# A graph-attention layer: gate bias added by TensorE, gate finished on ScalarE, one subtraction moved to GpSimd

## What was changed

- The gate's bias is split into three bfloat16 rows at the start, and one more product per graph (ones times these rows) adds it in ps_g. GpSimd's addition of the bias row goes.
- ScalarE takes tanh straight from PSUM, with scale 0.5/64, and later does 0.5 t + 0.5 with a Copy in the place where tanh was.
- The blend becomes out = (x + h) + (e - h - 1) g: VectorE's ELU step stands now ahead of hT_lo; GpSimd does e - h; VectorE does (e - h - 1) g ahead of the division and the last sum behind it.
- The clip of the table's r columns and its mask are one operation instead of two.

```diff
 # GpSimd, slot k
-                if live(n - 1):
-                    rl = (k - 1) % RING
-                    pool.wait_ge(q_ready, n)
-                    pool.tensor_tensor(gate[:, rl, :], gate[:, rl, :], Hb[:, :], ALU.add).then_inc(qb_ready, 1)
...
+                if live(c):
+                    pool.wait_ge(elu_ready, c + 1)
+                    pool.tensor_tensor(f1[:, pc, :], f1[:, pc, :], h[:, rc, :], ALU.subtract).then_inc(diff_ready, 1)
 # ScalarE
-                    act.wait_ge(qb_ready, k + 1)
-                    act.activation(gate[:, k % RING, :], gate[:, k % RING, :], ACT.Tanh, scale=0.5)\
+                    act.wait_ge(q_ready, k + 1)
+                    act.activation(gate[:, k % RING, :], gate[:, k % RING, :], ACT.Copy, bias=0.5, scale=0.5)\
                         .then_inc(gate_ready, 1)
...
-                    act.mul(gate[:, r0, :], ps_g[:, 0:D], 1.0 / WS).then_inc(q_ready, 1)
+                    act.activation(gate[:, r0, :], ps_g[:, 0:D], ACT.Tanh, scale=0.5 / WS).then_inc(q_ready, 1)
 # VectorE
+            def elu(k):
+                dve.wait_ge(ef_ready, c + 1)
+                dve.scalar_tensor_tensor(out=f1[:, pc, :], in0=ef[:, pc, :], scalar=1.0, in1=f1[:, pc, :],
+                                         op0=ALU.min, op1=ALU.max).then_inc(elu_ready, 1)
+            def finish(k):
+                dve.wait_ge(gated, c + 1)
+                dve.wait_ge(xh_ready, c + 1)
+                need(dve, stored[k // DG % 2], (k // RING) * 16)
+                dve.tensor_tensor(o_sb[:, rc, :], f1[:, pc, :], xh[:, rc, :], ALU.add).then_inc(o_ready, 1)
+            def apply_gate(k):
+                dve.wait_ge(diff_ready, c + 1)
+                dve.wait_ge(gate_ready, c + 1)
+                dve.scalar_tensor_tensor(out=f1[:, pc, :], in0=f1[:, pc, :], scalar=1.0, in1=gate[:, rc, :],
+                                         op0=ALU.subtract, op1=ALU.mult).then_inc(gated, 1)
...
-                    dve.tensor_scalar(r, r, CAP, None, ALU.min).then_inc(r_capped, 1)
-                    dve.wait_ge(r_capped, q + 1)
                     dve.scalar_tensor_tensor(out=r, in0=ind, scalar=0.0, in1=r, op0=ALU.is_equal,
-                                             op1=ALU.mult).then_inc(r_ready, 1)
+                                             op1=ALU.min).then_inc(r_ready, 1)
...
                 if live(m):
                     weigh(km, 2)
                     weigh(km, 3)
+                if live(c):
+                    elu(c)
                 if live(n1):
                     ...   # hT_lo
-                if live(c):
-                    mix(km - 1, 0)
                 if not live(n):
                     first_weights(km + 1)
-                if live(c):
-                    mix(km - 1, 1)
                 ...       # bn_aggr
-                if live(c):
-                    mix(km - 1, 2)
                 ...       # adj_m in even slots
                 if live(c):
-                    mix(km - 1, 3)
+                    apply_gate(c)
                 if live(n) and live(m):
                     divide(km)
+                if live(c):
+                    finish(c)
                 if live(n):
                     first_weights(km + 1)
 # TensorE
                     for c in range(KC):
-                        last = pe.matmul(g, lo[c], W_hi[:, 1, c, :], start=False, stop=(c == KC - 1))
-                    last.then_inc(gate_made, 1)
+                        pe.matmul(g, lo[c], W_hi[:, 1, c, :], start=False, stop=False)
+                    if n == 0:
+                        pe.wait_ge(bias_tab_here, 3 * 16)
+                    pe.matmul(g, ones_bf[:, :], bias_tab[:, :], start=False, stop=True).then_inc(gate_made, 1)
```

More of the change, by code:

```diff
@@ L50 @@
 EXW = NK + 1
+BR = P
+BC = D // BR
 W_, Q_, R_, U_ = (slice(i * H, (i + 1) * H) for i in range(4))
 WS = 64.0
-CAP = 1e13
 DEG = -200.0
@@ L85, in build @@
         shifts_tab = sb("shifts_tab", [P, NK], BF16)
-        Hb = sb("Hb", [P, D])
+        bias = sb("bias", [BR, BC])
+        bias_rest = sb("bias_rest", [BR, BC])
+        bias_part = sb("bias_part", [BR, 3, BC], BF16)
+        bias_tab = sb("bias_tab", [P, D], BF16)
         b1 = sb("b1", [P, D])
@@ L143, in build @@
         b_here = sem("b_here")
+        b1_ready = sem("b1_ready")
+        bias_here = sem("bias_here")
+        bias_tab_here = sem("bias_tab_here")
         proj_here = sem("proj_here")
@@ L151, in build @@
         shifts_split = sem("shifts_split")
-        b1_ready = sem("b1_ready")
+        bias_step = sem("bias_step")
         parts_ready = sem("parts_ready")
         q_ready = sem("q_ready")
-        qb_ready = sem("qb_ready")
         fb_ready = sem("fb_ready")
@@ L180, in build @@
         adj_ready = sem("adj_ready")
-        r_capped = sem("r_capped")
         r_ready = sem("r_ready")
@@ L192, in build @@
         ef_ready = sem("ef_ready")
-        mix_step = sem("mix_step")
+        elu_ready = sem("elu_ready")
+        diff_ready = sem("diff_ready")
+        gated = sem("gated")
         o_ready = sem("o_ready")
@@ L253, in _ @@
             sp.dma_start(adj_in[:, 0:DG, :], a_v[0]).then_inc(adj_here[0], 16)
-            for row, v in ((Hb, H_b), (b1, b_heads)):
-                sp.dma_start(row[:, :], v.rearrange("(o d) -> o d", o=1).broadcast_to((P, D))).then_inc(b_here, 16)
             sp.wait_ge(shifts_split, 1)
             sp.dma_start(shifts_tab[0:3, :], shifts_part[:, :, :]).then_inc(shifts_here, 16)
+            sp.wait_ge(bias_step, 5)
+            for j in range(3):
+                sp.dma_start(bias_tab[j:j + 1, :], bias_part[:, j, :]).then_inc(bias_tab_here, 16)
+            sp.dma_start(b1[:, :], b_heads.rearrange("(o d) -> o d", o=1).broadcast_to((P, D))).then_inc(b_here, 16)
             load(1, 1, 2 * DG)
@@ L283, in _, with setup_bias @@
             pool.tensor_copy(ident_bf[:, :], ident[:, :]).then_inc(idents, 1)
[L285 to L291, removed]
+            def setup_bias():
+                pool.wait_ge(bias_here, 16)
+                pool.tensor_scalar(bias[:, :], bias[:, :], WS, None, ALU.mult)\
+                    .then_inc(bias_step, 1)
+                pool.wait_ge(bias_step, 1)
+                pool.tensor_copy(bias_part[:, 0, :], bias[:, :]).then_inc(bias_step, 1)
+                pool.wait_ge(bias_step, 2)
+                pool.tensor_tensor(bias_rest[:, :], bias[:, :], bias_part[:, 0, :], ALU.subtract)\
+                    .then_inc(bias_step, 1)
+                pool.wait_ge(bias_step, 3)
+                pool.tensor_copy(bias_part[:, 1, :], bias_rest[:, :]).then_inc(bias_step, 1)
+                pool.wait_ge(bias_step, 4)
+                pool.tensor_tensor(bias_part[:, 2, :], bias_rest[:, :], bias_part[:, 1, :], ALU.subtract)\
+                    .then_inc(bias_step, 1)
             def slot(k):
@@ L296, in slot @@
                 r2, r3 = (k + 2) % RING, (k + 3) % RING
+                c = n - LAG - 1
+                rc, pc = c % RING, c % 2
                 if live(n - 1):
@@ L368, in table_parts, with setup_b1 @@
                 pool.sem_inc(parts_ready, 1)
-            every_slot(slot, {1: setup_rows, LAG: setup_b1})
+            def setup_b1():
+                pool.wait_ge(b1_ready, 1)
+            every_slot(slot, {-2: setup_bias, LAG: setup_b1})
         @block.scalar
@@ L407, in slot @@
                     act.wait_ge(norm_ready, n2 + 1)
-                    need(act, mix_step, (n2 - RING) * 3 + 2)
+                    need(act, diff_ready, n2 + 1 - RING)
                     need(act, xh_ready, n2 + 1 - RING)
@@ L438, in slot @@
                     act.wait_ge(gate_made, n + 1)
-                    need(act, mix_step, (n - RING) * 3 + 3)
-                    act.mul(gate[:, r0, :], ps_g[:, 0:D], 1.0 / WS).then_inc(q_ready, 1)
+                    need(act, gated, n + 1 - RING)
+                    act.activation(gate[:, r0, :], ps_g[:, 0:D], ACT.Tanh, scale=0.5 / WS).then_inc(q_ready, 1)
                     act.wait_ge(sd_made, n + 1)
@@ L450, in slot @@
                     act.activation(ef[:, p, :], f1[:, p, :], ACT.Exp, bias=minus_one[:, :]).then_inc(ef_ready, 1)
+            act.dma_start(bias[:, :], H_b.rearrange("(p c) -> p c", c=BC)).then_inc(bias_here, 16)
             act.dma_start(dst_row[:, :], w_dst.rearrange("a e o -> o (a e)")).then_inc(rows_here, 16)
@@ L478, in _ @@
             dve.memset(shifts_tab[:, :], 0.0)
+            dve.memset(bias_tab[:, :], 0.0)
             dve.memset(ones_bf[:, :], 1.0)
@@ L553, in divide @@
                     ALU.mult).then_inc(f_ready, 1)
-            def mix(k, step):
-                c, rc, pc = k, k % RING, k % 2
[L558 to L579, removed]
@@ new lines, in elu @@
+            def elu(k):
+                c, pc = k, k % 2
+                dve.wait_ge(ef_ready, c + 1)
+                dve.scalar_tensor_tensor(out=f1[:, pc, :], in0=ef[:, pc, :], scalar=1.0, in1=f1[:, pc, :],
```

(9 more changed lines are left out.)

## The computation

```python
h = jnp.maximum(_layernorm(x, axis=-1), 0.0)
# the layer, with feat_in = h
hh = jnp.einsum('bnd,ade->bane', feat_in, W)
th = jnp.tanh(hh)
attn = einsum(th, w_src) + swapaxes(einsum(th, w_dst), 2, 3)
attn = jnp.where(attn >= 0, attn, 0.2 * attn)
attn = jnp.where(~adj[:, None], -999.0, attn)
attn = softmax(attn, axis=-1)
feat_out = jnp.einsum('banm,bame->bane', attn, hh) + b
feat_out = elu(concat_heads(feat_out))
gate = sigmoid(feat_in @ H_w.T + H_b)
y = gate * feat_out + (1.0 - gate) * feat_in
out = x + y
```

## The kernel as it stood

| what | before |
|---|---|
| time, median of 3 runs | 506.47 us (506.38 to 506.78) |
| the profiled execution: its time, its span | 506.02 us, 504.1 us |
| TensorE products busy (share of the span) | 474.9 us (94%) |
| VectorE busy | 468.1 us (93%) |
| ScalarE busy | 316.7 us (63%) |
| GpSimd busy | 371.8 us (74%) |
| chain that ended last: VectorE, issue, TensorE | 54%, 22%, 17% |

### Profiler output for the unedited kernel

One profiled execution on the slowest core, in us unless ns is written; L12 is line 12 of the kernel. 1 busy time (PEld: TensorE's weight loads), 2 busy tenths in 40 slices (PEclk: granted clock), 3 DMA queues, 4 the chain that ended last, 5 costly groups with the idle time before them and its releaser, 6 DMA issues.

```text
span 504.1 us, 12996 instructions
## 1 busy us (share of the span) xinstructions
PE 474.9 (94%) x4074; PEld 383.0 (76%) x4074; DVE 468.1 (93%) x1032; ACT 316.7 (63%) x904; POOL 371.8 (74%) x776
## 2 busy tenths in 40 slices
PE   4989999999999999999999999999999999999983
PEld 2658877887778788778878877887787788778863
DVE  6447999999999999999999999999999999999876
ACT  4476766766676677667667766766776676667520
POOL 3677788787778878777887787778778777876511
PEclk9799999999999999999999999999999999999998
DMA  8020212040121204012120402212040221001021
GB/s 238 26 67 1 69 64 70 2 131 3 62 70 65 70 1 131 3 62 69 65 69 2 133 1 66 68 64 68 4 129 3 68 65 64 2 11 56 1 78 49
DMA packets 27371, 28.62 MB, mean 57 GB/s; under 512 B 9895, under 2 KB 27304, under 8 KB 27304
## 3 DMA queue, kind: packets, MB, share of 16 engines
q1 hardware_dynamic: 26502, 27.79, 17.5%
q10 hardware_dynamic: 802, 0.00, 0.1%
HBM read 15.21 MB, written 12.58 MB: 55 GB/s over the span
## 4 chain that ended last, share of the span: by engine, by line
DVE 54%; issue 22%; PE 17%; ACT 2%; POOL 2%; DMA 1%; DVEq 1%; POOLq 0%; SPq 0%; ACTq 0%
DVE Ew L534 17%; DVE ex L599 6%; PE ps_m L834 6%; DVE f L561 5%; DVE hT_lo L628 5%; DVE bn L620 5%; DVE f L550 3%; DVE f L572 3%; PE ps_o L712 3%; DVE uhv L608 3%; DVE adj_m L648 2%; DVE mv L639 2%; DVE rden L546 1%; DMA x_in<-x 1%; ACT ex L445 1%
## 5 line engine op out<-in xcount | busy, mean ns | idle before, releaser
L712 PEld LDWEIGHTS ps_o<-uhv,Ew 128*128 128x128 f32 x1536 | 235.6, 195 | 2.2 <-issue 2.1
L712 PE MATMUL ps_o<-uhv,Ew 128*128 128x33 f32 x1536 | 231.0, 235 | 0.8 <-DVE f L550 0.8
L534 DVE SCALAR_TENSOR_TENSOR Ew<-ps_X,adj_m 128x384 f32<-128x384 f32 x256 | 129.6, 548 | 5.5 <-PE ps_X L688 5.3
L450 ACT ACTIVATE ef<-f,minus_one 128x384 f32<-128x384 f32 x64 | 39.4, 615 | 89.6 <-POOL f L338 89.3
L338 POOL TENSOR_TENSOR f<-f,b 128x384 f32<-128x384 f32 x64 | 65.0, 1016 | 22.3 <-DVE f L550 22.2
L323 POOL TENSOR_SCALAR veps<-mv 128x1 f32<-128x1 f32 x64 | 30.0, 469 | 68.8 <-DVE mv L639 68.5
L310 POOL TENSOR_TENSOR gate<-gate,Hb 128x384 f32<-128x384 f32 x64 | 75.1, 1173 | 5.7 <-ACT h L411 5.0
L333 POOL TENSOR_TENSOR xh<-x_in,h 128x384 f32<-128x384 f32 x64 | 64.2, 1003 | 3.8 <-ACT h L411 3.6
L834 PEld LDWEIGHTS ps_m<-proj,thT 128*128 128x128 f32 x384 | 47.9, 191 | 21.9 <-issue 15.0
L755 PE MATMUL ps_hv<-W_hi,hT_hi 128*128 128x384 f16 x192 | 62.3, 325 | 1.8 <-DVE W_lo L665 1.8
L739 PE MATMUL ps_g<-W_hi,hT_hi 128*128 128x384 f16 x192 | 63.5, 331 | 0.0
(11 more groups left out here) (92 smaller groups left out, 1099.0 us busy)
## 6 DMA issues: line engine op xcount, KB each, us to landing
x_in<-x SPq DMA_DIRECT2D x15, 768.0 KB, 5.1
out<-o_sb SPq DMA_DIRECT2D x15, 768.0 KB, 3.6
adj_in<-adjT SPq DMA_DIRECT2D x16, 64.0 KB, 4.9
out<-o_sb SPq DMA_DIRECT2D x4, 192.0 KB, 1.9
W_sb<-W SPq DMA_DIRECT2D x1, 576.0 KB, 4.6
x_in<-x SPq DMA_DIRECT2D x1, 576.0 KB, 6.1
W_sb<-HwT SPq DMA_DIRECT2D x1, 576.0 KB, 7.5
x_in<-x SPq DMA_DIRECT2D x1, 192.0 KB, 2.6
```

The lines of the kernel that those rows point to most:

```text
L534: dve.scalar_tensor_tensor(out=Ew[:, u, :].rearrange("p (a i) -> p a i", a=UG), in0=ps_X[u % 2][:, 0:UG * P].rearrange("p (a i) -> p a i", ...
L712: last = pe.matmul(ps_o[:, cols], Ew[:, u, pos * P:(pos + 1) * P], uhv[:, k % RING, cols], start=True, stop=True)
```

## Forecast, written ahead of the run

TensorE was taken to set the pace, VectorE close behind. Mask wait -9, product +11, order +3 to +10, some 4 back from small waits: about 3 us more, 509 us, 8 times in 10 between 498 and 519.

## Measured

The kernel now needs 3.5% more time.

The changed kernel takes 523.88 us (median of 4 runs, 523.53 to 525.91) against 506.43 us before: a ratio of 1.0352, 95% interval 1.0325 to 1.0379. It is 17.5 us slower. The profiled execution has a span of 522.1 us against 504.1 us, 18.0 us more.

A forecast was written before the change was run, and what follows sets the result against it.

The forecast's parts named there:

- the order: VectorE's first ELU step, some 0.55 us, ahead of hT_lo against 0.46 us of slack: TensorE's transposes slip, +3 to +10 us.
- a last sum that may meet GpSimd's residual sum: VectorE's last sum, now after the division, may run into GpSimd's residual sum; no size given.
- The product: One added TensorE product of 384 columns per slot, 0.17 us each, 64 of them on the path: +11 us.
- The mask wait: TensorE's wait for VectorE's mask tile before the score products, 0.29 us per pair over 32 pairs, goes: -9 us.
- The 4 us of small waits: Some 4 us come back from small waits, not named one by one.
- The clip: VectorE's merged clip still meets GpSimd's sum, so only some 0.2 us per pair is saved.
- GpSimd's subtraction: Moving it saves VectorE 0.6 to 1.2 us a slot, but the gate product then waits 1.00 us for GpSimd.
- The strongest other side: VectorE loses 2 us per pair, nearly all TensorE waits (19 us) vanish, less 11 us of products: 498 us; faster: 0.35.

## Afterwards

### Why the prediction was wrong

The forecast was slower, which held; the size, about 3 us with an upper bound of 519 us, did not: it was 17.5 us. The direction was in part luck: of the terms of the sum, +11 us for the added product and -9 us for a removed wait were both worth next to nothing, and the term that was on the path was too small.

**Main cause.** The change put two operations into VectorE's list between the division and hT_lo, the low half of the transposed rows, for which TensorE's next transposes wait: the ELU step (0.54 us), set ahead of hT_lo, and the blend's last sum, set behind the division, where it collides with GpSimd's residual sum and takes 1.14 to 1.41 us instead of 0.55 us. The list into an odd slot grew from 4.06 to 5.87 us, and TensorE's wait in front of those transposes from 2.5 to 12.8 us in all. This list and the 1.81 us that TensorE then takes to the next division form a loop: 5.87 + 1.81 = 7.68 us, and the odd slots became 7.67 us long, against 7.11 us before. With the ELU step put back behind hT_lo alone, and all the rest of the change kept, the kernel took 503.3 us, about 20 us less and 0.45% faster than before the change; with the last sum put back ahead of the division alone it took 510.4 us. About 2 us of the 17.5 are of another kind: the start, where VectorE waited for the attention vectors until 12.99 us; that cause was read from the trace, and no run isolated it.

**The step that failed most: the order, put at 3 to 10 us.** The prediction compared 0.55 us of ELU with 0.46 us of slack ahead of the transposes, which was the right place and the right kind of mechanism. It named the other half, a last sum that may meet GpSimd's residual sum, but gave it no price, and it did not see that this sum had moved into the very list that ends in hT_lo. Nor was the slack 0.46 us, the gap in front of one group of transposes: what counts is the room in the whole loop. That was about 1.24 us in an odd slot (7.11 us, less 4.06 us of list and 1.81 us of TensorE, the last taken from the changed kernel), and the list grew by 1.81 us. The difference is the 0.56 us that the trace shows lost per odd slot; the even slots lost none, and the 63 slots together lost 15 us.

**The product: put at 11 us on the path.** It does take about 0.16 us in TensorE's list (with the ELU step back behind hT_lo, where the chain lay 92% on TensorE, leaving the product out took the even slots from 7.15 to 7.00 us), but it was not on the path, as it comes behind the last product for which VectorE's division waits. With it left out the changed kernel took 522.7 us, no change clear of the noise, and the wait for hT_lo rose from 12.5 to 18.4 us. Even with the ELU step back in place its removal brought only 1.3 us, not clear of the noise, since something else was as long (14.43 us a pair of slots, against 14.45 us); what it was is read from the chain alone, which lay 60% on GpSimd. The step failed because it took TensorE's busy 94% for the proof that TensorE sets the end, although the chain on the same page lay 54% on VectorE and 17% on TensorE.

**The mask wait: -9 us.** TensorE's wait for the mask tile ahead of the score products did go, 8.1 us to none. It brought nothing, because TensorE got a longer wait earlier in the slot. The 4 us of small waits that were also to come back had no row behind them, and no run shows them.

**The clip and GpSimd's subtraction.** That the merged clip would still stall on GpSimd's sum was wrong for this kernel: it took 206 ns, as the two happened to be apart. So the merge gave back about 1 us in each even slot, where 0.2 us had been counted, and the even slots lost nothing. With GpSimd's two sums, the residual sum and the head bias, exchanged, the same clip took 934 ns, and the even slots grew from 7.55 to 7.75 us. That the gate product would wait for GpSimd was right, 33.8 us in all, but off the path: with the ELU step back behind hT_lo that wait was 65.5 us, and the kernel was faster.

**The strongest other side, 498 us,** was that with VectorE's work gone nearly all of TensorE's waits would go. The work did go, 43 us of busy time, with the order of the change too, and the kernel was slower: busy time was the wrong measure. What the runs support of it is the 503.3 us with the ELU step behind hT_lo.

### What to carry to other kernels

Moving an operation within an engine's list is a change of its own: find the result for which another engine waits next, and add up all that now stands ahead of it, from the last wait of that engine on, stalls included. If that wait is for the other engine, add that engine's stretch too: here the two together were the length of a slot. Ask of every wait that a change removes which wait is the next, and of every added operation whether its engine would have waited there anyway. An operation handed to another engine may cost nothing even when its receiver idles for it, as long as that receiver has a later wait that takes the idle time up.

### What the runs showed of the hardware

VectorE's operations with two operands in SBUF and GpSimd's sums excluded each other here. The blend's last sum took 1.41 us when it started together with a GpSimd sum of 1.00 us, and 592 to 600 ns on average in the five runs in which the two were apart or VectorE's began first; a clip of 24 elements took 206 ns alone and 1.01 us beside a GpSimd sum of 1.00 us. In the kernel before, a clip with a single tensor operand also took 1.04 us beside such a sum. VectorE's operations with one operand in PSUM ran at 0.54 to 0.56 us beside the same sums. The Trainium skill, page "SBUF — State Buffer", section "SBUF: two separate sides", says that a VectorE operation with two SBUF inputs and a GpSimd operation that reads SBUF take a shared pair of ports for the whole instruction, whichever starts first, and that the other blocks fully. The traces agree: the last sum ended 0.41 to 0.42 us after GpSimd's sum, both when the two began together (1.41 us) and when it began 0.27 us later (1.14 us), and with GpSimd's two sums exchanged it was GpSimd's that took 1.24 us beside a VectorE sum that had begun first and took 0.55 us.

Not expected was how little of this is a property of an operation: the clip took 206, 217, 278, 690 and 934 ns on average in five orders of the same work. A stall that is removed at one place turned up at the next operation of that kind, and the order of the two engines' lists decided whether it stood on the path.
